# Delta-rule layer: scan steps of the state alone with the states in PSUM, read-outs by four chunks, and a solve of the left factor

**Trace summary.** One profiled execution on the slowest core, in us unless ns is written; L12 is line 12 of the kernel. 1 busy time (PEld: TensorE's weight loads), 2 busy tenths in 40 slices (PEclk: granted clock), 3 DMA queues, 4 the chain that ended last, 5 costly groups with the idle time before them and its releaser, 6 DMA issues.

```text
span 228.9 us, 3557 instructions; the slowest of 8 cores (223.0 to 228.9 us)
## 1 busy us (share of the span) xinstructions
PE 152.4 (67%) x692; PEld 110.0 (48%) x692; DVE 156.1 (68%) x404; ACT 64.8 (28%) x254; POOL 128.3 (56%) x184
## 2 busy tenths in 40 slices
PE   0436846588735928979589981968869887654720
PEld 0334635267513714646436571854655666533710
DVE  1116768907599429976499898678889878672553
ACT  3345233016020250320201251351312633333110
POOL 0041186869898399998799788068884210111000
PEclk9999999799985785999958996799979999995875
DMA  4932210300100042000640035000050130000000
GB/s 80 335 90 44 57 34 11 80 4 11 36 0 0 19 82 52 11 0 1 110 112 0 11 69 140 16 11 0 0 110 20 31 80 11 7 26 23 1 13 11
DMA packets 14182, 10.05 MB, mean 44 GB/s; under 512 B 6512, under 2 KB 12656, under 8 KB 14160
## 3 DMA queue, kind: packets, MB, share of 16 engines
q1 hardware_dynamic: 10080, 7.90, 14.8%
q10 hardware_dynamic: 3888, 1.71, 3.0%
q0 software_dynamic: 192, 0.20, 0.4%
HBM read 2.60 MB, written 0.52 MB: 14 GB/s over the span
## 4 chain that ended last, share of the span: by engine, by line
POOL 26%; DVE 23%; issue 20%; PE 19%; ACT 7%; DMA 1%; DVEq 1%; ACTq 1%; POOLq 0%; SPq 0%
POOL terms L442 8%; POOL pprod L401 6%; PE bank L541 5%; DVE ws L1120 5%; POOL rows L423 4%; POOL solve_tmp L419 4%; PE bank L510 4%; DVE states L1128 3%; PE bank L622 2%; PE bank L523 2%; PE bank L495 2%; DVE terms L442 2%; DMA xa<-x 1%; PE bank L587 1%; DVE solve_tmp L419 1%
## 5 line engine op out<-in xcount | busy, mean ns | idle before, releaser
L541 PE MATMUL bank<-terms,w1s 128*128 128x480 f32 (+7 forms) x128 | 57.5, 582 | 17.4 <-DVE terms L442 15.1
L541 PEld LDWEIGHTS bank<-terms,w1s 128*128 128x128 f32 x128 | 25.6, 218 | 36.1 <-issue 31.8
L1120 DVE TENSOR_TENSOR ws<-kwq,states 128x256 f32<-128x256 f32 x63 | 39.1, 621 | 3.3
L442 POOL TENSOR_TENSOR terms<-left,rows 128x416 f32<-128x416 f32 (+10 forms) x29 | 36.5, 1285 | 3.8 <-DVE rows L423 2.5
L1128 DVE TENSOR_REDUCE states<-ws 128x32 f32<-128x288 f32 x64 | 28.8, 450 | 5.2 <-ACT ws L851 0.9
L442 DVE TENSOR_TENSOR terms<-left,rows 128x512 f32<-128x512 f32 (+7 forms) x19 | 21.8, 1163 | 13.6 <-POOL rows L423 13.6
L401 POOL TENSOR_TENSOR pprod<-rows 128x256 f32<-128x256 f32 (+11 forms) x40 | 27.3, 710 | 0.9 <-PE bank L523 0.5
L419 POOL TENSOR_TENSOR solve_tmp<-pair,rows 128x192 f32<-128x192 f32 (+10 forms) x35 | 21.2, 605 | 4.5 <-ACT pair L794 0.8
L423 POOL TENSOR_TENSOR rows<-rows,solve_tmp 128x192 f32<-128x192 f32 (+10 forms) x35 | 20.2, 577 | 4.4 <-POOL solve_tmp L419 0.5
L523 PE MATMUL bank<-pprod,w1s 128*128 128x144 f32 (+1 forms) x96 | 19.3, 358 | 4.7 <-POOL pprod L401 4.7
L523 PEld LDWEIGHTS bank<-pprod,w1s 128*128 128x128 f32 x96 | 15.9, 214 | 8.4 <-issue 6.9
(11 more groups left out here) (137 smaller groups left out, 277.4 us busy)
## 6 DMA issues: line engine op xcount, KB each, us to landing
kwq<-made_k SPq DMA_DIRECT2D x8, 256.0 KB, 4.7
kwq<-made_k SPq DMA_DIRECT2D x12, 128.0 KB, 2.8
raw<-qkvb SPq DMA_DIRECT2D x16, 64.0 KB, 2.5
w2s<-pack SPq DMA_DIRECT2D x1, 961.5 KB, 8.9
raw<-qkvb SPq DMA_DIRECT2D x26, 32.0 KB, 2.0
cs<-consts SPq DMA_DIRECT2D x1, 801.5 KB, 6.1
u<-made_u ACTq DMA_DIRECT2D x8, 64.0 KB, 3.7
u<-made_u ACTq DMA_DIRECT2D x12, 32.0 KB, 2.0
```

Source lines behind the costliest of these rows:

```text
L442: tt(terms_of(s, j), left_of(s)[:, :, j, j:].unsqueeze(1).broadcast_to(shape), r[:, :, :, j:j + 1].broadcast_to(shape), ALU.mult).then_inc ...
L541: mm(dst[:, :, :, j:], ident, terms_of(s, j)[:, :, chunks], start=(j == 0), stop=False)
L1120: tt(w[:, :, :, 0:DK], scan_rows(s, at).unsqueeze(1).broadcast_to(shape), previous[:, :, C:].unsqueeze(2).broadcast_to(shape), ALU.mult).t ...
```

**Starting point.**

- time, median of 3 runs: 230.76 us (229.86 to 231.45)
- profiled execution, its span on the slowest core (core 2): 228.9 us
- spans of the eight cores: 223.0 to 228.9 us
- VectorE busy: 156.1 us (68%)
- TensorE busy, matmuls: 152.4 us (67%)
- GpSimd busy: 128.3 us (56%)
- ScalarE busy: 64.8 us (28%)
- GpSimd's row products (lines 384 and 388): 9.8 us

**Task.**

```python
def step(Sm, inp):                      # delta rule, one token
    qi, ki, vi, bi = inp
    Sk = jnp.einsum('bhkv,bhk->bhv', Sm, ki)
    upd = ki[..., :, None] * (vi - Sk)[..., None, :]
    Sm = Sm + bi[..., None, None] * upd
    oi = jnp.einsum('bhkv,bhk->bhv', Sm, qi)
    return (Sm, oi)
...
x = rmsnorm(hidden_states, ln1)
q = l2norm(silu(x @ Wq)); k = l2norm(silu(x @ Wk)); v = silu(x @ Wv); beta = sigmoid(x @ Wb)
o = delta_rule(q, k, v, beta)
h = hidden_states + o @ Wo
y = rmsnorm(h, ln2)
a = h + silu(y @ Wg) * (y @ Wu) @ Wd
x = layernorm(hidden_states + a)
out = layernorm(x + (fp8(x / s) * s) @ w8 + bias)
```

**Modification.** The states of the scan (`held`, eight in a ring), the sums of the query and key norms, and VectorE's products of the solve lie in PSUM bank 3. A scan step computes the next state alone: 128 products and 16 sums of 9 a lane instead of 256 and 32. The read-outs are formed apart, one product of 512 elements for four chunks, and TensorE sums them over the width (ten matmuls for half a segment), after which ScalarE copies them out. The solve runs on the left factor, of i*(16-i) products a chunk at step i, where it ran on the 16 columns of rows with 16*(7-j); those of segments 0, 2 and 4 are VectorE's, the others GpSimd's. The row products of all segments are VectorE's, and the right terms of segments 1 to 5 are all GpSimd's. The shifts of the layer norms move to GpSimd, the scaled input of the rounding and its magic numbers to PSUM, and the four orders are written anew. The diff, cut to its core:

```diff
 RC = 2
 RING = 16
+HELD = 8
+GROUP = 4
 SCAN_CHUNKS = S // C
 BY_SP = 5
 POOL_ROOTS = 4
-DVE_TERMS = ((0, 2, 4, 6), (0, 1, 2), (0, 1, 2), (0, 1, 2), (0, 1, 2), (0, 1, 2))
-
-KB_AT, Q_AT, W_AT, U_AT, ROWS = 0, 2 * DK, 3 * DK, 4 * DK, 5 * DK
+DVE_PAIRS = (0,)
+DVE_SOLVES = (0, 2, 4)
+DVE_TERMS = ((0, 2, 4, 6), (), (), (), (), ())
+
+KB_AT, Q_AT, K_AT, V_AT, ROWS = 0, 2 * DK, 3 * DK, 4 * DK, 5 * DK
 LN1_AT = 3 * D + H
...
         u = two("u", [P, TQ * V2 * max_chunks * R])
-        ws, zero_state = sb("ws", [P, RING, V2, R, SLOT]), sb("zero_state", [P, V2, R])
-        states = two("states", [P, MAX_M * TT // C, V2, R])
+        ws, zero = sb("ws", [P, RING, V2, DK, SLOT]), sb("zero", [P, 1])
...
+        lane_banks = [banks[i] for i in (5, 2, 4, 5)]
+
+        held = banks[3][:, 0:HELD * GS].rearrange("p (m v k) -> p m v k", m=HELD, v=V2)
+        ps_norm = [banks[3][:, HELD * GS + i * 2 * max_lane:HELD * GS + (i + 1) * 2 * max_lane] for i in range(2)]
+        ps_solve = banks[3][:, HELD * GS + 4 * max_lane:]
...
-        def solve(eng, tt, did, after, s):
+        def solve(eng, tt, did, after, s, coefs, product):
 
             n = lane_chunks(s)
-            eng.wait_ge(coef_ok, s + 1)
-            eng.wait_ge(prod_ok[s], 1)
-            eng.wait_ge(v_ok, s + 1)
-            if s >= 2:
-                eng.wait_ge(solved[s - 1], 1)
-            r = in_chunks(rows_of(s, W_AT, ROWS))
-            for j in range(C - 1):
-                shape = [P, X, n, C - 1 - j]
-                t = solve_tmp[min(s, 1)][:, 0:X * n * (C - 1 - j)].rearrange("p (x c i) -> p x c i", x=X, c=n)
-                k = did(tt(t, coefs_of(pair[s % 2], s, j)[:, :, 1:].unsqueeze(1).broadcast_to(shape),
-                           r[:, :, :, j:j + 1].broadcast_to(shape), ALU.mult))
-                yield
-                after(k)
-                added = tt(r[:, :, :, j + 1:], r[:, :, :, j + 1:], t, ALU.add)
-                if j < C - 2:
+            eng.wait_ge(left_ok, s + 1)
+            eng.wait_ge(kb_placed, s + 1)
+            x = left_of(s)
+            for i in range(C - 1, 0, -1):
+                shape = [P, n, i, R - i]
+                t = product[:, 0:n * i * (R - i)].rearrange("p (c j r) -> p c j r", c=n, j=i)
+                k = did(tt(t, coefs_of(coefs, s, i)[:, :, 0:i].unsqueeze(3).broadcast_to(shape),
+                           x[:, :, i:i + 1, i:].broadcast_to(shape), ALU.mult))
+                yield
+                after(k)
+                added = tt(x[:, :, 0:i, i:], x[:, :, 0:i, i:], t, ALU.add)
+                if i > 1:
                     k = did(added)
                     yield
                     after(k)
...
+            def read_out_sums(s):
+
+                n = seg_chunks(s)
+                dst = ps_yT[:, 0:n * V2 * C].rearrange("p (m v r) -> p m v r", m=n, v=V2)
+                if s == 0:
+                    pe.wait_ge(u_ok, TQ)
+                else:
+                    for arrived in u_in[s]:
+                        pe.wait_ge(arrived, 16)
+                take("transposed", (o_ok, s + 1))
+                for half in range(2):
+                    chunks = slice(half * n // 2, (half + 1) * n // 2)
+                    pe.wait_ge(oq_ok, groups_before(s) + (half + 1) * n // 2 // GROUP)
+                    for k in range(DK):
+                        mm(dst[:, chunks].rearrange("p m v r -> p (m v) r"), ident,
+                           oq[s % 2][:, half * n // 2 * V2:(half + 1) * n // 2 * V2, k, :], start=(k == 0), stop=False)
+                    quarters = slice(half * TQ // 2, (half + 1) * TQ // 2)
+                    for v in range(V2):
+                        last = mm(dst[:, chunks, v, :].rearrange("p (q c) r -> p q c r", q=TQ // 2), ident,
+                                  scan_values(s)[:, quarters, :, v, 0:C], start=False, stop=(v == V2 - 1))
+                    if half == 1:
+                        last.then_inc(osum_ok, 1)
+                    yield
+
...
             def select_read_out(s):
 
-                pe.wait_ge(scan_ok, scanned(chunks_before(s) + seg_chunks(s)))
-                if s == 0:
-                    pe.wait_ge(lanes_in, TQ)
-                    pe.wait_ge(u_ok, TQ)
+                pe.wait_ge(o_ok, s + 1)
                 take("transposed", (oT_ok, s + 1))
                 n = seg_chunks(s)
...
                 chunks = slice(i * RC, (i + 1) * RC)
-                rows_k, rows_u = made_of(s)
-                activation(rows_k[:, chunks].rearrange("p c r k -> p k c r"), ps_made(s)[:, 0:DK], ACT.Copy)
+                rows_s, rows_q, rows_u = made_of(s)
+                activation(rows_s[:, chunks].rearrange("p c r k -> p k c r"), ps_made(s)[:, 0:DK, :, C:], ACT.Copy)
+                yield
+                activation(rows_q[:, chunks].rearrange("p c k r -> p k c r"), ps_made(s)[:, 0:DK, :, 0:C], ACT.Copy)
                 yield
...
+            def copy_read_outs(s):
+                n = seg_chunks(s)
+                sc.wait_ge(osum_ok, s + 1)
+                if s >= 2:
+                    sc.wait_ge(osel_ok, s - 1)
+                activation(osum[s % 2][:, 0:n].rearrange("p m v r -> p (m v r)"), ps_yT[:, 0:n * V2 * C],
+                           ACT.Copy).then_inc(o_ok, 1)
+                yield
...
+                mean = mv[b][:, which, 0:n, 0]
+                did(nc.gpsimd.tensor_scalar(mean, mean, -1.0, None, ALU.mult))
+                after(did(root(rsl[b][:, which, 0:n], mv[b][:, which, 0:n, 1], n, 1.0, LN_EPS)))
+                tt(shift[b][:, which, 0:n], mean, rsl[b][:, which, 0:n], ALU.mult).then_inc((ln1_ok, ln2_ok)[which], 1)
+                yield
+
+            def coefs_then_solve(s):
+                pool.wait_ge(coef_ok[s], 1)
+                yield from solve(pool, tt, did, after, s, pair[s % 2], solve_tmp)
...
-                if s >= 2:
-                    dve.wait_ge(rows_ok[s - 2], 1)
-                squares = sq[i][:, 0:DK * 2 * n].rearrange("p (d w t) -> p w t d", d=DK, w=2)
-                for w in (1, 0):
-                    k = did(V.tensor_reduce(ss[i][:, w * n:(w + 1) * n], squares[:, w], AX_X, ALU.add))
-                    yield
-                after(k)
-                yield from rsqrt(rs[i][:, 0:2 * n], ss[i][:, 0:2 * n], 2 * n, 1.0, RMS_EPS, qk_temps[i])
-                tt(rsb[i][:, 0:n], rs[i][:, n:2 * n], raw_of(s)[:, 0, 3, :], ALU.mult).then_inc(norm_ok, 1)
-                yield
+                if s >= 1:
...
+                k = did(tt(square[:, 0:n], root[:, n:w], raw_of(s)[:, 0, 3, :], ALU.mult))
+                yield
+                after(k)
+                if s >= 2:
+                    dve.wait_ge(prod_ok[s - 2], 1)
+                    dve.wait_ge(kb_placed, s - 1)
+                    dve.wait_ge(msum_ok, rounds_before(s - 1))
+                tt(rows_of(s, KB_AT, Q_AT).rearrange("p (w e) t -> p w e t", w=2),
+                   raw_of(s)[:, :, 1, :].unsqueeze(1).broadcast_to([P, 2, DK, n]),
+                   square[:, 0:n].unsqueeze(1).unsqueeze(1).broadcast_to([P, 2, DK, n]),
+                   ALU.mult).then_inc(kb_ok[s], 1)
+                yield
+                tt(rows_of(s, Q_AT, V_AT).rearrange("p (w e) t -> p w e t", w=2),
+                   raw_of(s)[:, :, 0:2, :].rearrange("p d w t -> p w d t"),
+                   root.rearrange("p (w t) -> p w t", w=2).unsqueeze(2).broadcast_to([P, 2, DK, n]),
+                   ALU.mult).then_inc(rows_ok[s], 1)
+                yield
...
                 if n > 0:
                     dve.wait_ge(scan_ok, scanned(n))
-                shape = [P, V2, R, DK]
+                else:
...
+                shape = [P, V2, DK, DK]
                 w = ws[:, n % RING]
-                tt(w[:, :, :, 0:DK], scan_rows(s, at).unsqueeze(1).broadcast_to(shape),
-                   previous[:, :, C:].unsqueeze(2).broadcast_to(shape), ALU.mult).then_inc(scan_ok, 1)
+                tt(w[:, :, :, 0:DK], step_rows(s, at).unsqueeze(1).broadcast_to(shape),
+                   held[:, n % HELD].unsqueeze(2).broadcast_to(shape), ALU.mult).then_inc(scan_ok, 1)
                 yield
                 if at % lane_chunks(s) == 0:
                     dve.wait_ge(u_ok, TQ * s + tq + 1)
+                if n >= HELD - 1 and (n + 1) % GROUP == 0:
+                    dve.wait_ge(oq_ok, (n + 1 - HELD) // GROUP + 1)
+                dve.wait_ge(scan_ok, scanned(n) + 1)
+                V.tensor_reduce(held[:, (n + 1) % HELD].rearrange("p v k -> p (v k)"),
+                                w.rearrange("p v r e -> p (v r) e"), AX_X, ALU.add).then_inc(scan_ok, 1)
+                yield
+
+            def read_outs(g):
+
+                n = g * GROUP
+                s, at = seg_of(n)
+                dve.wait_ge(scan_ok, scanned(n + GROUP - 1))
+                for tq in range(at // lane_chunks(s), (at + GROUP - 1) // lane_chunks(s) + 1):
+                    if s == 0:
+                        dve.wait_ge(lanes_in, tq + 1)
+                    else:
```

(163 more changed lines are left out.)

139 lines of the change are left out of this document (68 added, 71 removed), and 73 rows, old and new, of tables (ACT_ORDER, DVE_ORDER, PE_ORDER, POOL_ORDER).

**After the run.** Run time went down by 4.4%.

The changed kernel takes 220.95 us (median of 4 runs, 220.01 to 221.91) where the kernel before takes 231.10; the ratio is 0.9555, with a 95% interval of 0.9495 to 0.9615. The profiled execution has a span of 219.6 us on its slowest core (core 0; the eight lie between 214.0 and 219.6). In some executions of a kernel the cores of one die have a lower granted clock and the time is some per cent longer: medians count these executions, ratios leave them out.

What follows compares the result with a forecast made beforehand. VectorE and GpSimd were taken to hold each other up, with TensorE the next limit; the middle gives back about 15 us, the tail takes 2, so 13 us less: 218 us, range 208 to 228.

Steps and rivals of the forecast that it cites:

- a product with a PSUM input: The gated product, reading PSUM over as many elements as the step multiply, averages 413 ns; an operand in PSUM seems to avoid hold-ups.
- VectorE was to lose 25 us: VectorE's net busy time: scan steps about 27 us less, right terms 17 less; read-out products, rows, solves 13, 6, 10 more.
- GpSimd was to lose 9 to 17 us: GpSimd's net: right terms +26 us, perhaps +18 without contention; solves about -21, shorter gaps -4, rows about -10.
- The 120 read-out matmuls: Small matmuls added on TensorE, 0.14 us for 64 columns and about 0.25 for 128: +20 us.
- a row of eight records: Profile row of the read-out selection on TensorE, read as eight matmuls taking 1.08 us, so 0.14 us for 64 columns.
- The middle: Part ahead of the tail, with TensorE's stretch from 25 to 200 us: gives back about 15 us.
- TensorE as the next limit: From 25 to 200 us TensorE, busy for 130.5 us, now needs 150; the stretch can hardly fall below 160.
- The tail after the scan: One read-out product, ten matmuls and a copy more, a scan step less: about +2 us.
- The strongest way to a slower kernel: TensorE's in-order queue delays key and term sums, all terms wait for GpSimd, longer tail: 235 us; chance of slower 0.07.

**Why the gain came, and where the prediction missed.**

The main cause is that the states, norms and solve products lie in PSUM, so that these VectorE instructions and GpSimd no longer hold each other up. With all three put back into SBUF and every instruction, size and order kept, the kernel took 230.1 us, 0.999 of the time before (0.993 to 1.005), against 0.9555 for the change as it was made. The work that the change removes, with the orders written for it, buys nothing that can be measured without this placement. With the states alone back the ratio was 0.982, with the norms and solve products alone 0.969: about 6 and 3 us.

This shows that the gain needs the placement, not that the placement is enough. The smaller step counts as well once the placement is there: a scan step made 0.20 us longer cost 6 to 7 us. The placement in the kernel before, without the smaller step, was not tried: its states, 512 numbers a lane for each of two buffers, fill a bank each.

The Trainium skill, "SBUF — State Buffer", section "Who interferes with whom", says that a VectorE instruction with two SBUF inputs contends with a GpSimd instruction that reads SBUF, and that one with at most one SBUF input, outside the two-port modes, does not. The traces agree: the step multiply took 276 to 290 ns with its state in PSUM and up to 1366 ns with it in SBUF, the median staying near 290, and the reduction, with one input, never left 268 to 313 ns in either. The same section counts the scaling by a constant among the instructions that can enter a two-port mode, and the first scaling of the norm sums did go from 210 to 407 ns on average with its one input in SBUF (longest 933 ns against 232).

Point by point:

- The forecast was 218 us and the measured time is 220.95. Direction and range held, but several terms behind the number did not, and some of them made up for each other.
- It took from the step multiply's average (621 ns against 0.44 us when GpSimd was quiet) and from a product with a PSUM input (413 ns) that the engines hold each other up and that PSUM avoids it. This was right, and weighed too lightly: the forecast made it one term among others and expected the removed work to pay as well.
- VectorE was to lose 25 us of busy time and lost 41.8. The forecast's own terms add up to 15 and not to 25: 27 for the scan steps and 17 for the right terms leave, 13, 6 and 10 for read-out products, rows and solves come. Measured, the scan steps lost 30.5 and the right terms 18.3, the read-out products cost 10.7 and rows and solves 12.0, which is 26.1 less. The other 15.7 us stood in no term: the roots and scalings of the norms, short dependent steps that were blocked too, went from 21.8 to 12.2 us, the shifts that moved to GpSimd gave 2.5, and small groups the rest. The forecast of the time did not use this sum.
- GpSimd was to lose 9 to 17 us and lost 20.1. Its terms took 2.16 ns an element (51.8 us for 23,936) instead of 2.63 (36.5 us for 13,856). Most of that is not the placement: with all three buffers in SBUF they still took 2.24 ns (53.6 us).
- The 120 read-out matmuls were sized at 20 us, from a row of eight records for what are four matmuls. They took 35.6 us (27.4 over the width and 8.2 for the values). TensorE's busy time still rose by 17.2 us only, near the 20 forecast, as other groups got shorter, the term sums from 57.5 to 50.7 us. That the total came near is luck.
- The middle was to give 15 us, with TensorE as the next limit. The scan did end 15.6 us earlier, and TensorE was busy for 24.6 of 25 us from 150 to 175 us. But with 84 of its matmuls left out the kernel took 220.3 us, and TensorE stood idle for 10 us longer: it was not the limit in the simple sense. So the middle gave the 15 us of the forecast without the limit that the forecast took them from. Since the granted clock fell as well (from 1.00 to 0.86 between 175 and 200 us), how much a lighter queue alone would be worth stays open.
- The tail after the scan was to grow by 2 us and grew by 6.3 (28.0 to 34.3 us). This is the term whose size brought the time off the forecast: with the scan's end 15.6 us earlier and the tail 6.3 us longer the gain is 10 and not 13 us. The read-out sums are not what filled it: with seven of eight left out it was 34.8 us (the last reduction starts at 183.2 us and takes 0.3; the span is 218.3). The store of segment 3 left at 211.4 us and had left at about 209.7 us before, so the earlier end of the scan did not reach the feed-forward work of the segments ahead of the last. In the chain that ended last TensorE's matmuls follow one another with few gaps from 178 to 192 us, beyond the end of the scan at 185.3; which of the waits keeps the tail long was not tested.
- The strongest way to a slower kernel, that TensorE's longer in-order queue and GpSimd's terms would delay the chain to 235 us, did not come. An order can do such damage, though: the kernel before with the new solve alone took 248.6 us, 18 us more, with GpSimd idle for 37.9 us before ScalarE's copies, which stand late in an order written for the old solve.

Why less work did not pay by itself is shown in part. A scan step made longer by 0.20 us, 12.6 us over the scan and 19.8 us of VectorE's busy time, cost 6 to 7 us, so about two thirds of such time falls into waiting. With the states in SBUF two read-out products lengthened by 3.1 us moved the next segment's rows by 3.2 us and GpSimd's pair products, which wait for them, by 3.2 us as well; as a mean over the eight cores that delay was 3.0 us, and 3.6 at the end of the scan. What 1 us of blocking costs depends on where it falls: 14.2 us with the states in SBUF cost 6 us, 14.3 us with the norms and solve products there cost 3. Which waits make this difference stays open.

**What to carry to other kernels.**

Where VectorE and GpSimd run side by side, look at the minimum, median and maximum of a VectorE instruction with two tensor inputs: a median at the unhindered time with a long maximum is time spent blocked, and a small operand moved to PSUM takes it away without a change to the work. Judge it by what stands behind the blocked instruction, above all if the blocking engine waits for that, and not by the blocked time alone (here 0.2 to 0.4 us of the kernel's time for each us). To test what an instruction's length costs, measure the distance between the steps: an added instruction of 0.48 us that overlapped its neighbours made the step 0.20 us longer. When a cheaper algorithm reads another input than the old one did, move that input's producer forward in the orders, or the saving turns into a longer wait.

**What the runs showed of the hardware.**

- With less TensorE work the granted clock was lower: with 84 matmuls left out the mean of the cores' clocks went from about 0.91 to 0.88. As a mean over the eight cores it fell from 1.00, which is 2.4 GHz, to 0.92 between 150 and 175 us and to 0.86 between 175 and 200 us, a mix of stretches at 2.4 and at 1.2 GHz, where the changed kernel held 1.00 with TensorE busy for 22.7 of the 25 us on its slowest core. Before 125 us it went both ways (0.80 to 0.84 between 50 and 75 us, 0.91 to 0.87 between 75 and 100).
- Blocking went mostly one way: with all three buffers in SBUF VectorE's busy time rose by 23.1 us, GpSimd's by 4.6.
- Beside the same 3.9 to 4.3 us of GpSimd's terms, two VectorE products of 512 elements took 1.28 us with one input in PSUM and 4.38 us, about the length of GpSimd's two instructions, with both in SBUF.
